# Attention 0: the output projection in three products of 16-bit halves, placed between values and shift

### Which function is being tuned?

```python
def _L0_attn_ref(x, w_qkv, b_qkv, w_out, b_out):
    qkv = jnp.einsum('bsd,dthe->bsthe', x, w_qkv) + b_qkv
    q, k, v = (qkv[:, :, 0], qkv[:, :, 1], qkv[:, :, 2])
    scores = jnp.einsum('bqhe,bkhe->bhqk', q, k) / jnp.sqrt(jnp.float32(head_dim))
    scores = scores - 1000000000.0 * (1.0 - causal)
    weights = jax.nn.softmax(scores, axis=-1)
    answers = jnp.einsum('bhqk,bkhe->bqhe', weights, v)
    out = jnp.einsum('bqhe,hed->bqd', answers, w_out) + b_out
    return out
...
h = _layernorm(x, axis=-1) * (1 + ca) + sa
x = x + ga * _L0_attn_ref(h, ...)
```

### What was edited?

The normalised output of a pair and the output weights are split in 16-bit high and low halves, and the projection becomes high x high + low x high + high x low. ScalarE makes `normed_high` after the exponential of unit 7, GpSimd makes `normed_low` between the additions of units 6 and 7; for the last pair VectorE makes it. GpSimd scales and splits the weights once, ahead of slot 0. The scales (16 in the weights, 16 in the normalised values, since the sums are no longer taken times 16) are taken out by `gate_out`. In `ORDER`, `out` moves ahead of `shift`.

```diff
-            link(nc.gpsimd.memset(chip.sum_ones[:], WS))
+            link(nc.gpsimd.memset(chip.sum_ones[:], 1.0))
...
-    ("max", 1, 0), ("values", 8), ("values", 9), ("max", 4, 1), ("score", 11), ("v",), ("shift",), ("out",),
+    ("max", 1, 0), ("values", 8), ("values", 9), ("max", 4, 1), ("score", 11), ("v",), ("out",), ("shift",),
...
+NORMED_AFTER_ACT, NORMED_UNIT_POOL = ("score", 7), 6
...
+        normed_high, normed_low = (sb(name, [P, 2, CHUNK], F16) for name in ("normed_high", "normed_low"))
+        gate_out = sb("gate_out", [P, BATCH], F32)
...
# TensorE, out
-                    pe.wait_ge(normed_ready, i)
+                    pe.wait_ge(out_ready, 1)
+                    pe.wait_ge(normed_low_ready, i)
+                    w_high, w_low = (chip.w_out_halves[:, half, where(i - 1)[1], :] for half in range(2))
                     for c in range(2):
-                        ins = pe.matmul(out[:, c, :], chip.w_out[:, where(i - 1)[1], :], normed[:, c, :], start=True, stop=True)
+                        ins = product(out[:, c, :], w_high, w_low, normed_high[:, c, :], normed_low[:, c, :])
...
# ScalarE
+                    if i >= 1 and x == (NORMED_AFTER_ACT if i < BATCH * PAIRS else ("earlier", NU - 1)):
+                        act.wait_ge(normed_ready, i)
+                        if i > 1:
+                            act.wait_ge(job_ready, turns[i - 1][("out",)].done)
+                        nc.scalar.copy(normed_high[:], normed[:]).then_inc(normed_high_ready, 1)
...
# GpSimd, called once, after later_weights()
+            def out_weights():
+                link(nc.gpsimd.tensor_scalar(gate_out[:], chip.mod[:, 0, GA, :], 1.0 / (WS * WS), None, ALU.mult))
+                link(nc.gpsimd.tensor_scalar(chip.w_out[:], chip.w_out[:], WS, None, ALU.mult))
+                link(nc.gpsimd.tensor_copy(chip.w_out_halves[:, 0], chip.w_out[:]))
+                link(nc.gpsimd.tensor_tensor(chip.w_out_halves[:, 1], chip.w_out[:], chip.w_out_halves[:, 0], ALU.subtract))
+                pool.sem_inc(out_ready, 1)
...
# GpSimd, in the loop over units 2 to 11
+                    if u == NORMED_UNIT_POOL + 1 and i >= 1:
+                        pool.wait_ge(normed_high_ready, i)
+                        nc.gpsimd.tensor_tensor(normed_low[:], normed[:], normed_high[:], ALU.subtract).then_inc(normed_low_ready, 1)
...
# VectorE, sum
+                    if i > 1:
+                        dve.wait_ge(normed_low_ready, i - 1)
                     nc.vector.tensor_tensor(normed[:], o_raw[:], inverse[:], ALU.mult).then_inc(normed_ready, 1)
+                    if i == BATCH * PAIRS:
+                        dve.wait_ge(normed_high_ready, i)
+                        nc.vector.tensor_tensor(normed_low[:], normed[:], normed_high[:], ALU.subtract).then_inc(normed_low_ready, 1)
# VectorE, out
-                    nc.vector.scalar_tensor_tensor(here, src[:].rearrange("p c n -> p (c n)"), chip.mod[:, 0, GA, batch:batch + 1], here, ALU.mult, ALU.add)\
+                    nc.vector.scalar_tensor_tensor(here, src[:].rearrange("p c n -> p (c n)"), gate_out[:, batch:batch + 1], here, ALU.mult, ALU.add)\
```

More of the change, by code:

```diff
@@ L884, in attention0 @@
         mean4_ready = sem("mean4_ready")
+        out_ready, normed_high_ready, normed_low_ready = sem("out_weights_ready"), sem("normed_high_ready"), sem("normed_low_ready")
         minus_ready = sem("minus_ready")
@@ L1205, in slot @@
                     later_weights()
+                    out_weights()
                 if not 0 <= i < BATCH * PAIRS:
@@ L1337, in run_job @@
                     batch, _ = where(i - 1)
+                    dve.wait_ge(out_ready, 1)
                     dve.wait_ge(bias_added, 4 * (batch + 1))
@@ L2162, in program @@
                 chip.w_out = keep("w_out", [P, PAIRS, CH], F32, att)
+                chip.w_out_halves = keep("w_out_halves", [P, 2, PAIRS, CH], F16, att)
                 chip.tokens = keep("tokens", [P, NTILE - OWN_TILES, CH], F32, att)
```

### Where does the old version spend its time?

How to read it: one execution, slowest core, us unless ns; L and a number is a source line. 1 busy time by engine, 2 the same in 40 slices (tenths; PEclk the granted TensorE clock), 3 DMA queues, 4 the chain that set the end, 5 groups by cost and what they waited for, 6 DMA issues and landing times. The chain is left out here.

```text
span 1363.8 us, 25410 instructions; the slowest of 8 cores (1348.1 to 1363.8 us)
## 1 busy us (share of the span) xinstructions
PE 1243.5 (91%) x9706; PEld 527.1 (39%) x9706; DVE 965.1 (71%) x2208; ACT 729.6 (53%) x1028; POOL 798.9 (59%) x573
## 2 busy tenths in 40 slices
PE   2499999999999999999999999999889985799787
PEld 2244444444444444444444444444344421122133
DVE  3757777787778787788777788767258787777145
ACT  2165555555555554555545554455267642376576
POOL 1455777667675577655667556665447643846166
PEclk9899999999999999999999999999968876799989
DMA  7000000000000000000000000000000002110000
GB/s 227 25 9 9 9 9 16 10 9 9 9 17 9 9 1 1 2 1 1 2 1 1 1 2 1 2 2 1 1 1 1 1 23 78 55 31 24 1 1 8
DMA packets 11371, 21.20 MB, mean 16 GB/s; under 512 B 1116, under 2 KB 5468, under 8 KB 10996
## 3 DMA queue, kind: packets, MB, share of 16 engines
q1 hardware_dynamic: 7092, 17.49, 4.1%
q10 hardware_dynamic: 4160, 2.10, 0.6%
HBM read 19.32 MB, written 0.26 MB: 14 GB/s over the span
## 5 line engine op out<-in xcount | busy, mean ns | idle before, releaser
L1218 POOL TENSOR_TENSOR total<-total,probs 128x1024 f32<-128x1024 f32 (+2 forms) x320 | 545.8, 1706 | 335.2 <-PE o L987 315.5
L1097 ACT ACTIVATE probs<-pair_banks 128x1024 f32<-128x1024 f32 (+2 forms) x320 | 240.1, 769 | 301.0 <-PE pair_banks L977 161.5
L1268 DVE CUSTOM_DVE_ANT_0 masked<-pair_banks,consts_sb 128x384 bf16<-128x384 f32 (+3 forms) x512 | 222.8, 486 | 31.9 <-PE pair_banks L1016 28.4
L987 PE MATMUL o<-probs,values 128*64 128x512 f32 (+3 forms) x1280 | 242.4, 482 | 0.4 <-ACT probs L1097 0.4
L1271 DVE TENSOR_REDUCE maxima<-pair_banks 128x2 f32<-128x1024 f32 x128 | 156.8, 1226 | 20.8 <-PE pair_banks L1016 14.2
L1597 POOL TENSOR_TENSOR hidden_low<-active,hidden_high 128x512 f16<-128x512 f32 x100 | 116.8, 1172 | 49.8 <-ACT hidden_high L1575 47.2
L1016 PE MATMUL pair_banks<-k_high,q_high 64*128 64x512 f16 (+3 forms) x768 | 128.2, 331 | 7.3 <-DVE maxima L1268 2.7
L961 PE MATMUL pair_banks<-q_high,k_high 64*128 64x512 f16 (+3 forms) x768 | 126.9, 327 | 4.0 <-ACT probs L1097 3.4
L963 PE MATMUL pair_banks<-q_high,k_low 64*128 64x512 f16 (+3 forms) x768 | 125.2, 323 | 0.0
L965 PE MATMUL pair_banks<-q_low,k_high 64*128 64x512 f16 (+3 forms) x768 | 125.2, 323 | 0.0
L977 PE MATMUL pair_banks<-shift,shift_rows 64*128 64x512 f16 (+3 forms) x768 | 125.2, 323 | 0.0
(11 more groups left out here) (316 smaller groups left out, 2508.8 us busy)
## 6 DMA issues: line engine op xcount, KB each, us to landing
w_raw<-in_w SPq DMA_DIRECT2D x16, 256.0 KB, 2.7
mlp_raw<-in_up SPq DMA_DIRECT2D x9, 256.0 KB, 2.8
mlp_raw<-in_down SPq DMA_DIRECT2D x9, 256.0 KB, 2.7
xT<-in_xT SPq DMA_DIRECT2D x1, 2048.0 KB, 18.0
tokens<-in_L_attn_x ACTq DMA_DIRECT2D x3, 512.0 KB, 28.0
w_qkv_raw<-in_w_qkv SPq DMA_DIRECT2D x3, 512.0 KB, 15.0
rope_sb<-in_rope SPq DMA_DIRECT2D x1, 1536.0 KB, 8.4
wmod<-in_wmod SPq DMA_DIRECT2D x1, 768.0 KB, 9.8
```

Of the source, the lines that this page charges most:

```text
L987: pe.matmul(o_psum[DH0 * s:DH0 * (s + 1), c, q0 - c * CHUNK:q0 - c * CHUNK + n], v[i % 2][:, j, s, :], probs_of(i, u)[:, s, :], start=(j = ...
L1097: nc.scalar.activation(probs_of(i, u), src[:, :, 0:unit(u)[3]], ACT.Exp, scale=SCALE).then_inc(probs_ready, 1)
L1218: nc.gpsimd.tensor_tensor(acc, acc, probs_of(i, u), ALU.add).then_inc(added, 1)
L1268: nc.vector.tensor_tensor_reduce(masked[turn.bank][:, s, 0:n], src[:, s, 0:n], const(chip, "mask_strip")[:, CHUNK - n:], 1.0, LOWEST, ALU. ...
```

### How fast was the old version?

| what | value |
|---|---|
| median of 3 runs | 1365.41 us (1364.68 to 1365.97) |
| the profiled execution's own time | 1365.65 us |
| its span, slowest core (core 3) | 1363.8 us; cores 1348.1 to 1363.8 us |
| mean granted TensorE clock | 0.947 to 0.965 by core |
| busy in the span | PE 91%, DVE 71%, POOL 59%, ACT 53% |
| output projection, the one job of 520 us | four f32 passes |
| ScalarE copy of 128x1024 f32 (`o_raw`) | 1.00 us |
| VectorE subtraction of 128x1024 (`q_low`) | 1.28 us |

### Faster or slower?

The edit cost 1.8% of the run time.

| | before | after |
|---|---|---|
| median, this comparison | 1365.69 us (1364.68 to 1369.91) | 1391.43 us (1388.23 to 1396.47) |
| ratio | | 1.0185, 95% interval 1.0154 to 1.0216 |
| attention stage: first pair's sum product to the last pair's, median of 8 cores | 875.5 us (874.0 to 876.9) | 902.3 us (901.1 to 903.5) |
| from that last sum product to the last update of `xT` by `out`, median | 10.9 us | 12.7 us |
| ScalarE waiting for GpSimd before an exponential, slowest core | 135.7 us | 191.6 us |

The change made the kernel 25.7 us slower. (Some executions of every kernel here run with a lower granted clock on the cores of a die and take up to 13% longer; the medians leave them out.) The loss lies in the attention stage, 26.8 us, and some 2 us in its tail.

A forecast was written before the change was run, and what follows sets the result against it. TensorE sets the slot of about 27.6 us before the change, then GpSimd's additions become the limit. 18 us in slots 1 to 15 plus 4 at the end less 5 given back: 17 us slower, 1382 us, range 1366 to 1395.

The forecast's parts named there:

- The main cause: GpSimd's run of ten additions: the new normed_low subtraction, 2.3 us, falls inside it and makes GpSimd the limit.
- TensorE's saving: Output projection on TensorE: six f16 passes take 1.30 us against 1.77, saving 0.47 us a slot, 15 us over 32.
- Slots with a weight split and no extra job: Slots 1 to 15, which split weights: GpSimd misses by 1.8 us, each grows about 1.3 - 0.1 us, some 18 us.
- the plus or minus 0.2 of the forecast: Slots from 16 on, with 2.2 us free on GpSimd: about as before, plus or minus 0.2 us.
- have more room and give some 5 us back: Slots with token jobs on TensorE: they have more room and give some 5 us back.
- The tail: Last sum pays the 2.3 us subtraction in full; last pair's closing copy and subtraction add 1.0 and 1.28: about 4 us.
- ScalarE's copy, and the earlier place: Copy after score 7 fits ScalarE's idle time; the earlier out product costs nothing, as VectorE is idle there.
- The strongest way to the other side: Small additions after the subtraction: GpSimd's extra work is swallowed, TensorE's 15 us stay, 1351 us; chance of faster 0.16.

### Why was the prediction right in direction, and which terms missed?

The forecast was 17 us slower, 1382 us; measured were 25.7 us slower, 1391.43 us. The attention stage is 32 slots, one for each pair of heads, numbered by the pair that they attend; a slot's time here is that from its sum product to the next, in the slowest core's trace. Sixteen slots have one extra job on TensorE (six named `h`, six `tokens`, three `raw`, one `gate`), and in the first sixteen GpSimd also splits weights.

**The main cause was named rightly.** It is GpSimd's subtraction `normed_low`, 2.13 us in each of 31 slots, put into a run of ten additions that had only 0.1 to 3.8 us to spare before the sum product. With that subtraction alone left out (the third product then multiplies zeros) the kernel took 1352.5 us, 0.5% less than before (ratio 0.9950); with it, 1.85% more. In the attention stage that is 865.9 against 902.3 us, 36.4 us for 66 us of work on GpSimd. That run kept the copy on ScalarE, the six passes and the new order, so none of those is the loss. The subtraction cost time in three ways, named below: at the sum product, at the last exponential, and on VectorE. How the 36.4 us divide among them is not shown, as a wait taken away in one place came back in another.

**TensorE's saving was over-counted.** The forecast took 0.47 us a slot, 15 us. The six 16-bit passes do take 1.30 us against 1.77. (The Trainium skill, "FP8 and Floating Point Precision", section "TensorE Precision Notes", gives a true FP32 product as four passes; 1.77 us for two products of 512 columns against 0.215 us for one 16-bit pass is 8.2 passes, which agrees.) But with the subtraction left out the stage gained only 9.6 us: the plain slots gained 0.5 us, from 27.6 to 27.1, and those with an `h` or `tokens` job next to nothing, 28.5 to 28.4 and 28.6 to 28.6. There the next queries wait for the bank of the extra job, whatever the projection takes.

**Slots with a weight split and no extra job: right in four of seven.** Forecast were 1.2 us more each; slots 5, 7, 8 and 15 grew by 1.1 us, and slots 4, 6 and 14, in which GpSimd has other work as well and had only 0.1 to 0.3 us to spare, by 1.8 to 1.9. The sum product waited for GpSimd there, 0.8 to 1.7 us, which it had not before. Slots 16, 24 and 27, without a split, grew by 0.2 to 0.3 us, about the plus or minus 0.2 of the forecast, but by another way: their sum product did not wait; `shift` and the queries did, for banks held by the late last exponential, 0.7 us more from the projection to the queries than with the subtraction left out (2.45 against 1.74 us). Slots 23 and 26 shrank by 0.7 us, as before the change TensorE had waited 0.8 us there for VectorE's `minus_max`, in the slowest core. Slot 22, with GpSimd's other work and no split, grew by 0.8 us.

**Slots with an extra job: wrong, and the largest miss.** The step was that the slots with token jobs "have more room and give some 5 us back". They had room at the sum product, 1.8 to 3 us before, and 0.7 to 2.2 us of it was left after, so nothing was late there. But the six `tokens` slots grew by about 6.3 us together and the six `h` slots by 6.8. All 16 slots with any extra job grew by 11.9 us (the three `raw` slots shrank by 0.45 us each), where the forecast comes to 4.6: 1.2 us for each of the eight among slots 1 to 15, less 5. That the `h` slots 2, 3, 10 and 11 grew by 1.1 us, near the 1.2 forecast for slots 1 to 15, is luck: it was not their sum product that waited. The forecast looked at one meeting point of GpSimd and TensorE, the sum product, and there is a second one ahead of it: the exponential of unit 11 waits for a buffer that the addition of unit 7 frees, and that addition now came after the subtraction. The wait grew from 0.96 to 2.93 us, and the projection behind it, in the same PSUM bank, waited 0.95 us. With a fifth buffer this wait went and the `h` slots without a weight split fell from 29.6 to 28.3 us; with the subtraction one addition later they fell to 28.4. The `tokens` slots did not fall in either run (29.7 us, and 31.3 in some with the fifth buffer): there the queries wait for a bank that ScalarE empties with the help of VectorE's small `mean`, and this took 1.1 to 1.25 us beside GpSimd's work, 0.2 before the change.

**The tail: 4 us forecast, about 7.4 measured.** The forecast charged the subtraction's 2.3 us once, at the last sum product, and 2.28 us for the closing copy and subtraction (4.6 in all, written as about 4). But both of the last two sum products already waited for GpSimd before, 0.7 and 3.6 us, and both periods ahead of them grew: by 5.6 us together, 1.9 in the first and 3.65 in the second. The stretch from the last sum product to the last update grew by 1.8. One part of the 3.65 is the clock: after a wait of 2.8 us for GpSimd the granted clock of TensorE was 0.87, 0.50 and 0.77 in the three following stretches of 2 us, and 9.33 us passed from that sum to the next first addition, 7.64 before.

**ScalarE's copy, and the earlier place: right.** With the old order put back the kernel took 1393.0 us (ratio 1.0249 to before) and the stage 903.4 us against 902.3, no better. With the copy kept and the subtraction left out the plain slots took 27.1 us, the full 0.47 us less, so the copy cost them nothing.

**The strongest way to the other side** (GpSimd's work swallowed, 1351 us) is what leaving the work out measured, 1352.5 us; with the work in, nothing that was tried swallowed it. One addition later the kernel took 1385.7 us (ratio 1.0191), with the subtraction on VectorE 1388.5 (1.0214), and with five buffers the stage was 903.6 us, no shorter than with four. What stays open is whether any place in the slot takes this subtraction for nothing; one in the next slot, ahead of the additions, where GpSimd waits some 8 us, was not tried, as the projection would have to move by a slot too.

### What carries over to other kernels?

When work moves from the engine that bounds the time to one that looks half idle, read where that idle time lies: GpSimd was busy 59% of the span, but its idle time stood ahead of its additions and what was left behind them was 0.1 to 3.8 us a slot. List every place where another engine waits for the loaded one, the reuse of its buffers included, not only its last result; each has slack of its own. Small instructions of a third engine count too, where it takes turns with the loaded one. And price the saving in each kind of slot, since a shorter job only helps where no other wait ends last.

### What did the runs show of the hardware?

VectorE and GpSimd took turns even on tiny operands: with the new subtraction of 128x1024 moved to VectorE it took 2.84 us beside GpSimd's addition and 1.22 where GpSimd was idle, and the GpSimd instruction after it 2.13 us in place of 1.16; with the subtraction on GpSimd one addition later, a VectorE operation of 128x16 (`minus_max`) took 2.08 us in place of 0.2, ending within 0.1 us of GpSimd's subtraction. The Trainium skill's "SBUF — State Buffer", section "SBUF: two separate sides", calls the pair of ports that the two share an exclusive lock; it agrees with these numbers. The kernel before has this too, and there, by the starts, it hangs on which of two instructions is first. In the first two lines (slot 23) GpSimd's addition starts 0.01 us ahead of `minus_max`; in the other two (slot 24) both show the same start:

```profile
745.66 1.80 POOL L1218 TENSOR_TENSOR total<-total,probs 128x768 f32<-128x768 f32 x1
745.67 1.85 DVE L1279 TENSOR_SCALAR minus_max<-maxima 128x16 f16<-128x16 f32 x1
```

```profile
774.20 0.20 DVE L1279 TENSOR_SCALAR minus_max<-maxima 128x16 f16<-128x16 f32 x1
774.20 1.84 POOL L1218 TENSOR_TENSOR total<-total,probs 128x768 f32<-128x768 f32 x1
```

The first slot took 28.5 us, the second 27.6.

And with a fifth buffer of exponentials a wait of TensorE of 2.7 us before a sum product was followed by a granted clock of 0.62 and 0.53 (of the two levels 1.2 and 2.4 GHz, mostly the lower) in the next two stretches of 2 us, which made that stretch of the slot 1.6 us longer, so that this wait cost more than itself. Waits of 1.4 to 1.7 us before a sum product left the stretch at 7.81 us, and of five waits of 2.05 to 2.07 us for a bank in the same run three were followed by the lower clock and two were not.
